# A fused state-space and mixing block on one core: v formed in PSUM by ScalarE and an identity matmul, and one more B product on VectorE in every second batch

**Trace summary.** The page is one execution under the profiler, slowest core; times in us unless marked ns, Lnnn a source line. Parts: engine busy times, 40 slices in busy tenths (PEclk is TensorE's granted clock), DMA queues, the critical chain, the costliest instruction groups (busy, mean ns, idle before and its releaser), DMA issues.

```text
span 925.7 us, 9126 instructions
## 1 busy us (share of the span) xinstructions
PE 820.6 (89%) x2414; PEld 392.1 (42%) x2414; DVE 883.8 (95%) x980; ACT 689.8 (75%) x1145; POOL 860.4 (93%) x418
## 2 busy tenths in 40 slices
PE   8978988998989989898998989989898998977984
PEld 5433433353444535344353444435343453524543
DVE  6899899999999999999999999999999999999986
ACT  5877667768877778777778777777887777867673
POOL 2989799998999999999999999999999999999983
PEclk9999999999999999999999999999999999999998
DMA  4536344544544445454454554444544445445411
GB/s 128 211 141 192 138 144 155 170 149 172 161 168 159 156 162 179 151 180 153 149 192 150 172 172 148 174 158 154 179 148 171 158 143 170 159 167 166 145 60 34
DMA packets 55796, 144.37 MB, mean 156 GB/s; under 512 B 5146, under 2 KB 22594, under 8 KB 55746
## 3 DMA queue, kind: packets, MB, share of 16 engines
q1 hardware_dynamic: 54098, 143.78, 46.3%
q10 hardware_dynamic: 1648, 0.03, 0.1%
HBM read 138.55 MB, written 5.24 MB: 155 GB/s over the span
## 4 chain that ended last, share of the span: by engine, by line
DVE 43%; issue 22%; ACT 17%; POOL 9%; PE 7%; DMA 1%; DVEq 0%; POOLq 0%; ACTq 0%
DVE h L883 28%; DVE dbu L766 9%; POOL prod L410 6%; ACT da L700 4%; PE y_acc L1060 3%; ACT hn L521 2%; ACT L537 2%; ACT dt L490 2%; DVE v L785 2%; DVE bn L756 2%; POOL dbu L421 1%; ACT L541 1%; ACT dtu_ps L567 1%; ACT xz L648 1%; DVE o L799 1%
## 5 line engine op out<-in xcount | busy, mean ns | idle before, releaser
L410 POOL TENSOR_TENSOR prod<-h,bc 128x1024 f32<-128x1024 f32 x254 | 595.2, 2366 | 42.1 <-DVE h L883 41.7
L883 DVE TENSOR_TENSOR_SCAN h<-da,dbu 128x512 f32<-128x512 f32 x512 | 595.2, 1203 | 23.7 <-ACT da L700 22.0
L1060 PE MATMUL y_acc<-prod,ident 128*128 128x512 f32 x1024 | 487.7, 604 | 46.2 <-POOL prod L410 46.2
L700 ACT ACTIVATE da<-dt,neg_a 128x512 f32<-128x512 f32 x512 | 348.4, 686 | 198.4 <-DVE h L883 197.1
L1060 PEld LDWEIGHTS y_acc<-prod,ident 128*128 128x128 f32 x1024 | 184.7, 191 | 286.8 <-issue 174.0
L766 DVE TENSOR_TENSOR dbu<-dtu_ps,bc 128x1024 f32<-128x1024 f32 x175 | 209.9, 1199 | 0.0
L421 POOL TENSOR_TENSOR dbu<-dtu,bc 128x1024 f32<-128x1024 f32 x79 | 187.1, 2368 | 0.0
L1141 PE MATMUL misc<-hT,tap_wT 128*128 128x512 f32 (+1 forms) x240 | 116.1, 598 | 11.3 <-ACT hT L490 9.7
L1141 PEld LDWEIGHTS misc<-hT,tap_wT 128*128 128x128 f32 x240 | 44.3, 190 | 73.2 <-issue 49.1
L1097 PE MATMUL misc<-xz,xp_wT 128*128 128x512 f32 x60 | 31.0, 641 | 20.2 <-ACT gates L656 13.8
L429 POOL TENSOR_TENSOR dtu<-dt,xz 128x1024 f32<-128x1024 f32 x15 | 35.4, 2359 | 0.0
(11 more groups left out here) (178 smaller groups left out, 712.6 us busy)
## 6 DMA issues: line engine op xcount, KB each, us to landing
bc<-bc_scratch SPq DMA_DIRECT2D x127, 1024.0 KB, 5.3
xr<-in_L_attn_x SPq DMA_DIRECT2D x16, 256.0 KB, 2.9
out<-o SPq DMA_DIRECT2D x15, 256.0 KB, 5.0
bc_scratch<-low SPq DMA_DIRECT2D x16, 64.0 KB, 4.9
bc<-bc_scratch SPq DMA_DIRECT2D x1, 512.0 KB, 3.8
h<-in_L_attn_in_proj_w SPq DMA_DIRECT2D x2, 128.0 KB, 3.7
out<-v SPq DMA_DIRECT2D x2, 128.0 KB, 1.8
out_w<-in_L_attn_out_proj_w SPq DMA_DIRECT2D x1, 128.0 KB, 3.9
```

Source lines behind the costliest of these rows:

```text
L410: nc.gpsimd.tensor_tensor(prod[:, t % PROD_RING], h[:, t % H_RING], c_row(t), ALU.mult).then_inc(prod_made, 1)
L700: nc.scalar.activation(da[:, half], dt[:, u % 2, half], ACT.Exp, scale=neg_a[:, half, s:s + 1]).then_inc(da_made, 1)
L883: nc.vector.tensor_tensor_scan(h[:, t % H_RING, half], da[:, half], dbu[:, t % DBU_RING, half], 0.0, ALU.mult, ALU.add).then_inc(scanned, 1)
L1060: last = nc.tensor.matmul(y_acc[:, half], ident[:], prod[:, t % PROD_RING, half], start=False, stop=(s == S - 1))
```

**Old kernel.**

| | us |
|---|---|
| median of 3 runs | 928.73 (927.9 to 929.04) |
| the profiled execution, device time | 927.86 |
| its span | 925.7 |
| DVE busy | 883.8 (95%) |
| POOL busy | 860.4 (93%) |
| PE busy | 820.6 (89%) |
| ACT busy | 689.8 (75%) |

**Reference program.**

```python
x = x + layernorm(A(layernorm(x)))      # A(h) = h + mamba(layernorm(h) * gamma + beta)
x = x + layernorm(F(layernorm(x)))      # F(x) = sigmoid(xr W_r) * (relu(xk W_k)**2 W_v)

# mamba: 256 inner channels, 16 states
xin, z = split(h @ in_w);  xc = silu(causal_conv4(xin))
dt, B, C = split(xc @ x_w);  dt = softplus(dt @ dt_w + b)
state[s] = exp(dt * A[s]) * state[s] + dt * xc * B[s]     # a scan over the 512 tokens
y = sum_s state[s] * C[s] + xc * D
out = (y * silu(z)) @ out_w
```

**Patch.**

- **v.** `take_v` is gone. ACT gets `x_scale` (step 13, slot 1), which writes r * x to a new tile `xs`, four instructions; PE opens `outproj` with one identity matmul of `xs` (128x512) and adds its eight matmuls onto it; ACT gets `v_out` (step 5, slot 1), which copies the bank to v and frees it.
- **B products.** In odd batches state 3 goes from POOL to DVE, which makes it at step 1.
- **Stages.** `hn` moves from slot 0 to slot 1 of step 6, `bn_out` from step 4 to step 7, slot 2.
- **Start.** 9 matmuls instead of 12; DVE makes the dbu of step 9 already at step 5; in batch 0 `hn` and the statistics of batches 2 to 4 stand elsewhere.
- **End.** `o_scale` of batch 12 goes behind `value_out` of batch 13; `ft` and `value` of batch 14 stand half a step earlier; the second `late_point` is split, so that the last batch's part waits for less; PE runs six matmuls that compute nothing before the last transposes.

```diff
-RAMP = 6
+FIRST_MADE_AT = {0: 0, 1: 1, 2: 2, 4: 3, 5: 4, 7: 5, 9: 5}
...
-    "hn": (-26, 0), "ht": (-23, 1), "conv_out0": (-19, 0), "conv_out1": (-17, 0), "z_out0": (-16, 0),
+    "hn": (-26,1), "ht": (-23, 1), "conv_out0": (-19, 0), "conv_out1": (-17, 0), "z_out0": (-16, 0),
...
+    "x_scale": (13,1), "v_out": (21, 1), "x1_scale": (27, 0), "f_scale": (44, 1), "ft": (47, 1), "key_out": (49, 0), "key_sq": (49, 1),
...
-    "bn_front": (-46, 1), "bn_mid": (34, 1), "gate_y": (18, 2), "take_o": (52, 0), "bn_out": (52, 2),
-    "take_v": (21, 0), "bn_attn": (23, 1),
+    "bn_front": (-46, 1), "bn_mid": (34, 1), "gate_y": (18, 2), "take_o": (52, 0), "bn_out": (55,2),
+    "bn_attn": (23, 1),
...
-    ("outproj", 14): (243, 0), ("take_v", 14): (244, 0), ("bn_attn", 14): (244, 0), ("take_o", 12): (245, 0),
+    ("outproj", 14): (243, 0), ("v_out", 14): (243, 1), ("bn_attn", 14): (244, 0), ("take_o", 12): (245, 0),
...
+    ("hn", 2): (7, 1), ("log_var", 3): (6, 1), ("rstd", 3): (7, 0), ("shift", 3): (6, 0), ("bn_front", 4): (9, 0),
...
-PLACED = WEIGHTS | {("value_out", 251, 1): KEPT[0], ("value_out", 254, 0): KEPT[1]}
+PLACED = WEIGHTS | {("value_out", 250, 1): KEPT[0], ("value_out", 254, 0): KEPT[1]}
...
 def by_pool(t):
-    return t > 0 and t % S in POOL_STATES
+    return t > 0 and t % S in POOL_STATES and (t // S % 2 == 0 or t % S != POOL_STATES[1])
...
+                u = unit_at("x_scale", t, slot)
+                if u is not None:
+                    x_ready(act, u)
+                    act.wait_ge(rstd_made, u + 1)
+                    if u > 0:
+                        act.wait_ge(filled[bank_of("outproj", u - 1)], count_of("outproj", u - 1))
+                    for j in range(TILES):
+                        last = nc.scalar.activation(xs[:, j, :], xr[:, u % X_RING, j, :], ACT.Identity,
+                                                    scale=r[:, u % STAT_RING, 16 + j:17 + j])
+                    last.then_inc(x_scaled, 1)
+                u = unit_at("v_out", t, slot)
+                if u is not None:
+                    wait(act, x1_scaled, u)
+                    evacuate("outproj", u, v[:].rearrange("p j d -> p (j d)"), ACT.Identity)
...
-            late_point(2, 4, 16, 5)
+            late_point(2, 4, 12, 4)
+            late_point(3, 12, 16, 5)
...
-            for _ in range(12):
+            for _ in range(9):
...
                 u = unit_at("outproj", t, slot)
                 if u is not None:
-                    pe.wait_ge(y_gated, u + 1)
+                    pe.wait_ge(x_scaled, u + 1)
...
                     dst = bank_free("outproj", u)
+                    nc.tensor.matmul(dst[:], ident[:], xs[:].rearrange("p j d -> p (j d)"), start=True, stop=False)
+                    pe.wait_ge(y_gated, u + 1)
                     for j in range(TILES):
                         for half in range(HALVES):
                             last = nc.tensor.matmul(dst[:, j * P:(j + 1) * P], yg[:, half, j * P:(j + 1) * P],
-                                                    out_wT[:, half, :], start=(half == 0), stop=(half == HALVES - 1))
+                                                    out_wT[:, half, :], start=False,
+                                                    stop=(j == TILES - 1 and half == HALVES - 1))
...
+            for _ in range(6):
+                nc.tensor.matmul(misc[0][:], ident[:], tap_wT[:, 0], start=True, stop=True)
```

More of the change, by code:

```diff
@@ L91 @@
                               "silu", "dtu")} | {"hn": 2, "bn_front": 3, "log_var": 2, "rstd": 2}
-AFTER = {"take_o": KEPT[0], "bn_out": KEPT[0], "o_scale": KEPT[0], "out_add": KEPT[0], "out_store": KEPT[0]} | {
+AFTER = {"x_scale": LAST, "v_out": LAST, "take_o": KEPT[0], "bn_out": KEPT[0], "o_scale": KEPT[0], "out_add": KEPT[0], "out_store": KEPT[0]} | {
     name: LAST for name in ("gate_y", "outproj", "take_v", "bn_attn", "x1_scale", "x1_add", "bn_mid", "f_scale", "back_tr",
                             "ft", "key", "key_out", "key_sq", "gate", "tanh", "value")}
-PLACED = WEIGHTS | {("value_out", 251, 1): KEPT[0], ("value_out", 254, 0): KEPT[1]}
+PLACED = WEIGHTS | {("value_out", 250, 1): KEPT[0], ("value_out", 254, 0): KEPT[1]}
 for stages, count in ((AT, UNITS), (POINT_AT, POINTS)):
@@ L129, in dve_makes_at @@
 def dve_makes_at(t):
-    at = lambda made: made - (0 if made < 3 else 1 if made < RAMP else DBU_AHEAD)
-    return [made for made in range(max(t, 0), t + DBU_AHEAD + 1) if at(made) == t and made < STEPS and not by_pool(made)]
+    at = lambda made: FIRST_MADE_AT.get(made, made - DBU_AHEAD)
+    return [made for made in range(max(t, 0), t + 2 * DBU_AHEAD + 1) if at(made) == t and made < STEPS and not by_pool(made)]
 def by_pool(t):
-    return t > 0 and t % S in POOL_STATES
+    return t > 0 and t % S in POOL_STATES and (t // S % 2 == 0 or t % S != POOL_STATES[1])
 def pool_made(t):
@@ L211, in mamba_sandwich @@
         yg = sb("yg", [P, HALVES, L])
+        xs = sb("xs", [P, TILES, P])
         v = sb("v", [P, TILES, P])
@@ L736, in _ @@
             nc.scalar.preload_act_table_set(EXP_LN_SET)
-            late_point(3, 16, 20, 7)
+            late_point(4, 16, 20, 7)
         @block.vector
@@ L777, in side_work @@
                     nc.vector.tensor_tensor(yg[:], y_acc[:], xz[:, u % XZ_RING, 1], ALU.mult).then_inc(y_gated, 1)
-                u = unit_at("take_v", t, slot)
-                if u is not None:
-                    b = bank_of("outproj", u)
-                    dve.wait_ge(filled[b], count_of("outproj", u))
-                    dve.wait_ge(rstd_made, u + 1)
-                    wait(dve, x1_scaled, u)
-                    for j in range(TILES):
-                        last = nc.vector.scalar_tensor_tensor(
-                            out=v[:, j, :], in0=xr[:, u % X_RING, j, :], scalar=r[:, u % STAT_RING, 16 + j:17 + j],
-                            in1=misc[b][:, j * P:(j + 1) * P], op0=ALU.mult, op1=ALU.add)
-                    last.then_inc(drained[b], 1)
                 u = unit_at("bn_attn", t, slot)
@@ L968, in _ @@
                                         ALU.subtract).then_inc(last_c, 1)
-            dve.wait_ge(late_rstd, 3)
+            dve.wait_ge(late_rstd, 4)
             for j in range(TILES):
```

10 lines of the change are left out of this document (5 added, 5 removed).

**Outcome.** Change in run time: -2.8%.

The changed kernel takes 902.49 us (median, 901.39 to 903.6), the kernel before beside it 928.39: a ratio of 0.9721, 95% interval 0.9704 to 0.9738, or 2.8% less. The forecast was 900.7, range 893 to 914. The profiled execution took 902.07, its span 900.3, against 927.86 and 925.7: 25.8 us less where the sum said 28.1.

What follows compares the result with a forecast made beforehand. DVE was taken as the bound, held up by ACT's order at two places. Terms -15.3 + 9.0 - 13.0 - 3.5 - 3.0 - 2.3 = -28.1 us gave 899.8 from 927.86 profiled, 900.7 as median; range 893 to 914.

Steps and rivals of the forecast that it cites:

- DVE sets the pace, ACT's order is what is wrong: Every batch: DVE works 53.84 of 54.93 us; `hn` and `soft` on ACT make it wait 0.98 us for `da`.
- D: The start, batches 0 and 1: shorter DVE waits and three matmuls fewer gain 3.5 us, between 0 and 5.7.
- A: v off DVE in 15 batches: `take_v`'s 1.02 us each gained, 15.3 us, its replacement on ACT and PE hidden.
- B: One more B product on DVE in the 8 odd batches: 1.12 us each, a sure loss of 9.0 us.
- The rival on POOL: POOL sets the even batches: seven lose 0.8 us each, 906.3 us, or 915 if its idle time stays; chance 0.13.
- C: Steps 6 to 8: moving `hn` and `bn_out` removes DVE's waits for `da`, gaining 13.0 us, between 0 and 15.6.
- the walk: One batch timed by its rows' prices: step 8 starts 2.1 us earlier, DVE and the `da` both at 381.2.
- about half is gained: 1.1: Batch 1: ACT instead of DVE waits for `outproj`, so about half of DVE's 2.29 us wait goes.
- E: Batch 15: two waits for `da`, 1.33 and 0.95, go and PE's last sums start 0.7 earlier; gain 3.0 us.
- F: The end: six matmuls raise PE's clock for the last transposes, split `late_point` gives its factor earlier; gain 2.3 us.
- The slower rival: ACT becomes the bound: 2.14 us of `x_scale` and `v_out` go one to one into later `da`; 948.7 us, chance 0.05.

Runs made afterwards that it cites:

- the first experiment: The changed kernel with POOL making five B products in every batch, no extra one on DVE: 901.37 us, 0.9717 of the kernel before.
- the last: The changed kernel with extra B product every fourth batch only, `v_out` of batch 0 one and a half steps later, batch 13's end scaling in two pairs: 899.24 us, 0.9693.

**Why the prediction was right, and where it missed.**

- **DVE sets the pace, ACT's order is what is wrong:** right, with less room than I thought. DVE now takes 53.4 us a batch on average with the extra products, and POOL would take 53.5 without them. That the time came within 2 us of the forecast owes something to luck, as the two errors in D went opposite ways.
- **A**, 15.3 us: the price holds (1.09 a batch, 1.02 forecast), the cover too (`v_out` at 416.64 without a wait). By the rule of the Trainium skill, page "ScalarE: Activation LUTs", section "Rules for kernel authors", which gives additions and multiplications to VectorE, v belonged on DVE; v there costs 20.2 us here, some of it by PE's clock, and 1.09 in every regular batch, so the measurement decides against the rule in this place.
- **B**, +9.0: 1.0 each as DVE's work. "Sure" was the wrong word for a loss: without the product nothing is won, as POOL then sets the pace. The rival on POOL is thus the true one for the kernel without B. In batch 1 the product cost more than its 1.12, by way of PE's idle time (see D).
- **C**, -13.0: 11.6 by the run that undoes it, which undoes a part of D too. A regular batch gives 0.92 where the walk had 1.08; what is missing is the 0.17 us that DVE still waits at step 8, where the walk had the two engines meet at once.
- **D**, -3.5: right in sum by two errors. The waits for `da` ahead of `gate_y` of batch 0 shrank from 5.0 to 1.9 us, more than I took, though the scatter of the start, 1.7 us, is larger than the 1.1 by which it missed. The step that failed is batch 1, "about half is gained: 1.1": nothing was gained. `gate_y` came 2.4 us earlier but `outproj` ended where it had (97.19 against 97.05), as the identity matmul has no cover there and PE stayed longer at its lower clock. The term was read from rows of a batch 1 without an extra product. In two runs that have none there either, DVE waits 1.04 and 0.96 in place of 2.29, so the half is gained; with the product PE is idle 1.1 us longer, and the gain is gone.
- **E**, -3.0: too large by about 0.9 up to the last scan. I took both waits as gone; the copy that moved ahead waits for an output transfer, and so a smaller wait, 1.10, came in their place. No wait for a DMA had entered the term. Of the 0.7 for PE's last sums 0.4 came, behind that scan: `gate_y` of batch 15 follows it by 2.69 us in place of 3.08.
- **F**, -2.3: both parts came, and some of the clock's was lost again. The wait of 0.62 us for the factor is gone, as forecast. From f to the last store the change takes 9.48 us where the kernel before took 10.56, 1.1 less in place of 1.8, since DVE's scaling beside POOL's addition took 1.0 back; against the run without the six matmuls the gain is 1.4. The last store also took 3.6 us to the end of the span, not 2.8. That second loss isn't the change's for certain: it was 2.8 to 2.9 in the first experiment, in the run with v on DVE, in that with every fourth product and in the last, and 3.5 to 3.9 in the other eight, and most of these keep the change's order of work at the end. Why it differs stays open.

The slower rival fell because its condition, the idle time ahead of two `da`, was not met (`x_scale` took 1.26 us, not 1.56); the run with x scaled twice shows that it would begin some 0.7 us later on ACT.

**What to carry to other kernels.**

An operation that is dearer on another engine is still worth moving there when it fits into a place where that engine waits anyway, so cost it by the wait it replaces and measure the room by doubling it. When the first engine has been relieved, ask at once which floor is next and move just enough from the second engine with it; here one product in two batches, or four in the whole run. A term that was read from rows of the kernel before has to be read again where another term of the same sum changes those rows, as the extra product did in batch 1. Everything that comes earlier also meets other work than before: check what else stands there, a transfer that still reads the buffer or an instruction of another engine on the same memory.

**What the runs showed of the hardware.**

DVE is held up by POOL in two kinds of instruction: a tensor-scalar operation on 128x128 took 1.28 us in place of 0.335, ending with POOL's addition (892.40 to 893.68 against 892.32 to 893.59), and products of two operands in SBUF took 1.74 and 1.75 us where the two of before took 1.27 together. Both ended some 0.55 us after an instruction of POOL, less than their own usual length. What POOL does beside it matters: while POOL scaled o, with one operand in SBUF beside the factors (891.17 to 892.24), the first of the four DVE scalings took 0.39 where the fourth took 1.28 (891.57 to 891.96), and ended ahead of POOL's. The Trainium skill, page "SBUF — State Buffer", section "Who interferes with whom", says that these engines share a pair of ports, that `tensor_scalar` in its faster modes and instructions with two inputs in SBUF contend for it, and that the later one blocks until the first is done. The rows of the slow instructions agree with it; the row of 0.39 us beside POOL's scaling shows no such block.

PE fell to its lower level of clock in the middle of work, not only at the end: 0.50 and 0.63 in the stretches after 5.64 us of idle time in batch 1, and 0.67 after 2.07 us in a regular batch of one experiment. After the same 2.07 us in another batch of that execution it stayed at 1.00. Where it fell, the slower clock cost PE 1.7 us, of which 1.48 reached DVE.
